# Twenty expert slots from an early table, in one program block with the attention

**Profiler page.** How to read it: one execution, slowest core, us unless ns; L and a number is a source line. 1 busy time by engine, 2 the same in 40 slices (tenths; PEclk the granted TensorE clock), 3 DMA queues, 4 the chain that set the end, 5 groups by cost and what they waited for, 6 DMA issues and landing times. The chain is left out here.

```text
span 997.0 us, 30615 instructions
## 1 busy us (share of the span) xinstructions
PE 898.0 (90%) x10700; PEld 790.0 (79%) x10700; DVE 690.6 (69%) x1811; ACT 632.7 (63%) x1234; POOL 417.8 (42%) x540
## 2 busy tenths in 40 slices
PE   3899999998999999999996059999999999999994
PEld 2688887787877877778875048999999999999994
DVE  5667788787877878878785525766666666666662
ACT  2688888787878878878874035455555555555551
POOL 5334456547556475465534501332323232323232
PEclk9799999999999999999998569999999999999997
DMA  4222122313222353233432456333333333333322
GB/s 136 70 77 86 36 85 77 109 40 124 75 83 73 122 158 106 74 138 102 135 110 95 109 212 230 56 57 55 52 50 51 49 53 49 51 50 52 51 36 24
DMA packets 61892, 84.82 MB, mean 85 GB/s; under 512 B 9872, under 2 KB 55312, under 8 KB 59568
## 3 DMA queue, kind: packets, MB, share of 16 engines
q1 hardware_dynamic: 47216, 63.98, 20.7%
q0 software_dynamic: 13296, 18.00, 11.1%
q10 hardware_dynamic: 1232, 0.88, 0.4%
HBM read 49.86 MB, written 31.92 MB: 82 GB/s over the span
## 5 line engine op out<-in xcount | busy, mean ns | idle before, releaser
L1488 POOL DMA_INDIRECT out<-yw,rb x71 | 111.8, 1575 | 308.4 <-DVE yw L1459 235.5
L1421 ACT ACTIVATE h<-s_ps,b1t,inv 128x128 f32<-128x128 f32 x288 | 107.7, 459 | 88.3 <-PE s_ps L1372 87.4
L1421 ACT ACTIVATE h<-u_ps,b1t,inv 128x128 f32<-128x128 f32 x280 | 104.6, 462 | 87.2 <-PE u_ps L1372 86.3
L1442 DVE TENSOR_SCALAR hs<-h,hsc 128x512 f16<-128x512 f32 x142 | 69.5, 489 | 121.8 <-ACT h L1421 110.5
L661 ACT ACTIVATE pt<-gen,escale 128x512 f32<-128x512 f32 x128 | 86.7, 686 | 45.6 <-PE gen L442 35.5
L1444 DVE SCALAR_TENSOR_TENSOR hs<-h,hsc,hs 128x512 f16<-128x512 f32 x142 | 106.7, 751 | 5.1
L1372 PE MATMUL s_ps<-xt,w1s 128*128 128x128 f16 x1728 | 105.7, 221 | 2.5 <-issue 1.7
L1229 POOL DMA_INDIRECT xrec<-rec,idx x64 | 79.1, 1236 | 59.1 <-DVE idx L1032 43.0
L1372 PEld LDWEIGHTS s_ps<-xt,w1s 128*128 x1728 | 100.7, 99 | 3.5 <-issue 3.0
L1386 PE MATMUL pv_ps<-w2s_sb,hs 128*128 x864 | 100.6, 273 | 0.7 <-issue 0.7
L1372 PE MATMUL u_ps<-xt,w1s 128*128 128x128 f16 x1680 | 99.7, 219 | 0.0
(11 more groups left out here) (237 smaller groups left out, 1737.2 us busy)
## 6 DMA issues: line engine op xcount, KB each, us to landing
wl<-L_ffn_W SPq DMA_DIRECT2D x16, 1024.0 KB, 5.8
rb<-xrec SPq DMA_DIRECT2D x71, 132.5 KB
w2s<-wst SPq DMA_DIRECT2D x8, 1024.0 KB
w2s_sb<-w2s SPq DMA_DIRECT2D x8, 1024.0 KB, 15.4
xin<-x SPq DMA_DIRECT2D x32, 128.0 KB, 3.5
cin<-ctx SPq DMA_DIRECT2D x32, 128.0 KB, 2.1
xres<-x SPq DMA_DIRECT2D x32, 128.0 KB
out<-x SPq DMA_DIRECT2D x32, 128.0 KB, 1.9
```

The lines of the kernel that those rows point to most:

```text
L1421: ins = act.activation(h32[n % HBANKS][:, m % HB, :], hbank[n % HBANKS][:, o:o + SLOT], ACT.Gelu, scale=inv1[:, bass.ds(ex, 1)].bitcast(F3 ...
L1488: pool.indirect_dma_start(out[:, :], bass.IndirectOffsetOnAxis(ap=rb[j][:, D + NE:D + NE + 1], axis=0), yw[s % 2][:, :], None, compute_op= ...
```

**Timings so far.**

| | us |
|---|---|
| median of three runs | 996.12 (995.37 to 998.42) |
| the profiled execution's own time | 998.81 |
| span in its profile | 997.0 |
| TensorE busy | 898.0 (90%) |
| VectorE busy | 690.6 (69%) |
| ScalarE busy | 632.7 (63%) |
| GpSimd busy | 417.8 (42%) |

**Task.**

```python
# x, ctx: 32 blocks of 128 tokens, D = 256; 16 heads of 16; 8 experts, H = 1024, top 2
def layer(x, ctx):
    q, k, v = heads(layernorm(x) @ Wq + bq), heads(ctx @ Wk + bk), heads(ctx @ Wv + bv)
    s = alpha * 4.0 * (q @ k.T) / (norm(q)[:, None] + norm(k)[None, :]) ** 2
    x = x + merge(softmax(s) @ v) @ Wo + bo
    y = layernorm(x)
    p, idx = top_k(softmax(y @ Wr), 2)
    w = p / sum(p)
    return x + sum(w[e] * (gelu(y @ W1[e] + b1[e]) @ W2[e] + b2[e]) for e in idx)
```

**Modification.** Once pairs 0 to 11 are routed (iteration 14 of the pipeline), a first table is made: of each expert's tiles that are already full, the first twenty in all become slots 0 to 19. Their records are loaded when the last context rows have been projected, and W2 when the last attention values are done; the second block is gone, and the slots follow the attention in the same programs. Pair 15's projection, norm, logits, choice, counts and scatters are put between the first slots. A second table, after slot 7, gives the other 51 slots. Record transposes go through one PSUM bank (`gen1`) instead of two, ten record buffers stand in place of eight, the two queues' padding stores are now on one, and the stores of pair 15's `x1` are issued by ScalarE.

```diff
+SOON = 20
+SOON_PAIR = 11
...
         def ranks(p)
+                if p in (SOON_PAIR, NP - 1):
+                    ins = pe.matmul(g[:, 4 * NE:5 * NE], ones_b[:, :], acc_cnt[:, :], start=True, stop=True)
+                if p == SOON_PAIR:
+                    ins = pe.matmul(g[:, 5 * NE:6 * NE], ones_f[:, :], b1ss[:, :], start=True, stop=True)
...
         def positions(p)        # VectorE
+                if p == SOON_PAIR:
+                    soon_tables()
+            def soon_tables():
+                step(dve.tensor_copy(tiles_i[:, :], cnt_f[:, :]))
+                step(dve.tensor_scalar(tiles_i[:, :], tiles_i[:, :], SLOT.bit_length() - 1, None, ALU.logical_shift_right))
...
+                step(dve.tensor_scalar(ends[:, :], ends[:, :], float(SOON), None, ALU.min))
...
+                slots(0, SOON, ends, taken).then_inc(sig("soon"), 1)
...
         sync_program
+            sp.wait_ge(*at("soon", 1))
+            sp.wait_ge(*dma("scat", 4 * (SOON_PAIR + 1)))
+            for b in range(2):
+                sp.wait_ge(*at(f"v{b}", NP))
+            for s in range(U - 1):
+                load_records(s)
+            store_w2(NP - 1)
+            sp.wait_ge(*at("pv3", NP))
+            for e in range(NE - 1):
+                load_w2(e)
...
+            for s in range(U - 1, SOON):
+                load_records(s)
+            sp.wait_ge(*at("cnt_i", 1))
...
+            sp.wait_ge(*at("tables", 1))
+            for s in range(SOON, NSLOT):
+                load_records(s)
...
         tensor_program, behind the attention's loop
+            project_out(0, NP - 1)
+            heads_back(1, NP - 1)
+            for s in range(3):
+                turn_records(s)
+            experts = [expert_of(pe, s) for s in range(3)]
+            first_product(0, experts[0])
+            turn_on(1, NP - 1)
+            first_product(1, experts[1])
+            project_out(1, NP - 1)
+            turn_y(0, NP - 1)
+            for s in range(NSLOT):
+                if s + 3 < NSLOT:
+                    turn_records(s + 3)
+                if s + 2 < NSLOT:
+                    first_product(s + 2, experts[2])
+                if s == 0:
+                    logits(0, NP - 1)
+                    turn_y(1, NP - 1)
+                if s == 1:
+                    logits(1, NP - 1)
+                if s == 4:
+                    ranks(NP - 1)
...
+                second_product(s, experts[0], ...)
...
         vector_program, behind the attention's loop (the scales now come ahead of this)
+            residual(0, NP - 1)
+            heads_back(1, NP - 1)
+            take_records(0)
+            take_records(1)
...
+            split_hidden(0, experts[0])
+            take_records(2)
+            residual(1, NP - 1)
+            split_hidden(1, experts[1])
+            for s in range(NSLOT):
...
+                weigh(s, experts[0])
+                if s == 1:
+                    choose(NP - 1)
+                if s == 2:
+                    counts(NP - 1)
+                if s == 5:
+                    shares(NP - 1)
+                if s == 6:
+                    positions(NP - 1)
+                if s == 7:
+                    last_tables()
...
         gpsimd_program, behind the attention's loop
+            for b in range(2):
+                norm_again(b, NP - 1)
+            for b in range(2):
+                record_low(b, NP - 1)
+            for s in range(NSLOT):
+                add(s)
+                if 5 <= s < 9:
+                    for i in range(2):
+                        scatter(s - 5, i, NP - 1)
```

More of the change, by code:

```diff
@@ L143, in turn, with bank_free @@
     def turn(what, p):
-        return gen[place[what, p] % 3]
-    def turn_free(what, p):
-        i = place[what, p] - 3
+        return gen[bank_of[place[what, p]]]
+    def bank_free(bank, end):
+        i = max(i for i in range(end) if bank_of[i] == bank)
         return at(turns[i][2], turns[i][3])
     def pe_turn(pe, what, p):
-        if place[what, p] >= 3:
-            pe.wait_ge(*turn_free(what, p))
+        i = place[what, p]
+        if bank_of[i] in bank_of[:i]:
+            pe.wait_ge(*bank_free(bank_of[i], i))
@@ L153, in pe_turn @@
         return turn(what, p)
+    wo_sb = alloc(ctx, "wo_sb", [P, DC, D], F32)
+    wr_sb = alloc(ctx, "wr_sb", [P, DC, NE], F32)
+    bop = alloc(ctx, "bop", [RROWS, D], BF16)
+    escale = alloc(ctx, "escale", [P, 1], F32)
+    idf = alloc(ctx, "idf", [P, P], F32)
+    idb = alloc(ctx, "idb", [P, P], BF16)
+    lstrict = alloc(ctx, "lstrict", [P, P], BF16)
+    rank8 = alloc(ctx, "rank8", [P, 4, NE], F32)
+    padrec = alloc(ctx, "padrec", [P, REC], I32)
+    mhalf = alloc(ctx, "mhalf", [P, 1], F32)
@@ new lines, in build @@
+    io8 = alloc(ctx, "io8", [P, 4, NE], I32)
+    tok = alloc(ctx, "tok", [P, 1], I32)
+    osb = alloc(ctx, "osb", [P, 512], F32)
+    rz = alloc(ctx, "rz", [P, 4, 4], F32)
+    on = alloc(ctx, "on", [P, D], F32)
+    ot = alloc(ctx, "ot", [P, DC, P], F32)
+    xres, x1, xn2 = [[alloc(ctx, f"{name}{b}", [P, D], F32) for b in range(2)] for name in ("xres", "x1", "xn2")]
+    xn2t = alloc(ctx, "xn2t", [P, DC, P], F32)
+    rec = [alloc(ctx, f"rec{b}", [P, 4, REC], I32) for b in range(2)]
+    r = {k: alloc(ctx, f"r_{k}", [P, 4, NE], F32)
+         for k in ("l", "q", "eq", "v", "oh1", "oh2", "w1", "w2", "pos", "m1", "m2")}
@@ new lines, in build @@
+    rs = {k: alloc(ctx, f"rs_{k}", [P, 4], F32)
+          for k in ("l1", "l2", "d", "e", "vm", "sm", "v1", "v2", "pos1", "pos2")}
+    hot = alloc(ctx, "hot", [P, 4, NE], BF16)
+    acc2 = alloc(ctx, "acc2", [P, 4, NE], BF16)
+    idx = alloc(ctx, "idx", [P, 2, 4], I32)
+    b1ss = alloc(ctx, "b1ss", [P, NE], F32)
+    lm_bufs = [[alloc(ctx, f"lm{b}_{k}", [P, w], F32) for k, w in (("st6", 6), ("mv", 2), ("var", 1), ("rstd", 1))]
+               for b in range(2)]
+    taken = alloc(ctx, "taken", [P, NE], F32)
@@ L155, in build @@
+    shift = alloc(ctx, "shift", [P, NE], F32)
+    weight = alloc(ctx, "weight", [P, NE], F32)
     with ExitStack() as a:
+        pair = lambda stack, name, shape, dt: [alloc(stack, f"{name}{b}", shape, dt) for b in range(2)]
         wq_sb = alloc(a, "wq_sb", [P, DC, D], F32)
@@ L171, in build @@
         arec = alloc(a, "arec", [P, 1], I32)
-        escale = alloc(a, "escale", [P, 1], F32)
         colscale = alloc(a, "colscale", [P, 2 * NH], F32)
         signs = alloc(a, "signs", [P, 2 * NH], F32)
[L175 to L183, removed]
+        xin, xn = pair(a, "xin", [P, D], F32), pair(a, "xn", [P, D], F32)
+        cin = pair(a, "cin", [P, 2, DC, P], F32)
+        xct = pair(a, "xct", [P, DC, P], F32)
+        stats = lambda stack, name: [[alloc(stack, f"{name}{b}_{k}", [P, w], F32) for k, w in
+                                      (("st6", 6), ("mv", 2), ("var", 1), ("rstd", 1))] for b in range(2)]
+        norm_bufs = {"ln": stats(a, "ln")}
+        qk = alloc(a, "qk", [P, 2, 2 * NH, DK], F32)
+        qk2 = alloc(a, "qk2", [P, 2, 2 * NH, DK], F32)
+        qu = pair(a, "qu", [P, NH, DK], F32)
+        ku = pair(a, "ku", [P, 2, 2, 4, 2, DK], F32)
+        n2 = alloc(a, "n2", [P, 2, 2 * NH], F32)
+        na = {k: alloc(a, f"na_{k}", [P, 2, 2 * NH], I32 if k in ("mant", "ex") else F32)
+              for k in ("mant", "ex", "exf", "ln", "ah", "y", "y2", "n2y2", "rn", "coef", "r1", "r2")}
+        ar = alloc(a, "ar", [P, 2, 2, RROWS], BF16)
+        kbr = pair(a, "kbr", [RROWS, P], BF16)
+        qt, kt = pair(a, "qt", [P, 2, P], F32), pair(a, "kt", [P, 2, 2, P], F32)
+        aq = pair(a, "aq", [RROWS + NSPLIT, P], BF16)
+        uk = pair(a, "uk", [RROWS + NSPLIT, NH * P], BF16)
+        vz = pair(a, "vz", [P, 2, NH, VC], F32)
+        th, tw = pair(a, "th", [P, 1024], F32), pair(a, "tw", [P, 2, 4, P], F32)
+        tm = pair(a, "tm", [P, 8], F32)
+        mhl = pair(a, "mhl", [P, 2, 8], BF16)
+        negb = alloc(a, "negb", [P, P], BF16)
+        pt = pair(a, "pt", [P, 2, 512], F32)
         wl = alloc(a, "wl", [P, 2048], F32)
@@ L190, in build @@
         wcl = alloc(a, "wcl", [P, 1], F32)
[L192 to L205, removed]
@@ L216, in build @@
[L216 to L234, removed]
+        norm_bufs["lm"] = lm_bufs
         def weight_tile(which, ex, part):
@@ L239, in weight_tile, with slot_bcast, expert_of @@
             return wst[:, part, :]
-        def slot_bcast(t):
-            return t[0:1, :].unsqueeze(1).to_broadcast([1, NSLOT, NE])
+        def slot_bcast(t, n):
+            return t[0:1, :].unsqueeze(1).to_broadcast([1, n, NE])
+        def expert_of(eng, s):
+            if s == 0:
+                eng.wait_ge(*at("soon", 1))
+            if s == SOON:
+                eng.wait_ge(*at("tables", 1))
+            return eng.value_load(slot_e[0:1, s:s + 1], min_val=0, max_val=NE - 1)
         def sync_program(sp):
@@ L326, in sync_program @@
+            sp.wait_ge(*dma("stw", NE))
+            load_w2(NE - 1)
+            for e in range(NE):
+                sp.wait_ge(*dma(f"ldw2_{e}", 1))
```

(218 more changed lines are left out.)

358 lines of the change are left out of this document (88 added, 270 removed).

**Predicted.** Where the change acts, a waiting chain was the bound, no engine at its limit. First product 40 us sooner, less about 3 (last-pair work), 4 (VectorE in slots) and 3 us (first table): net 30 us, 966 us, range 957 to 975.

**Outcome.** Change in run time: -2.5%.

The kernel after takes 972.07 us (median of 9 runs, 967.72 to 974.43) against 997.12 us of the kernel before on the same chips (10 runs, 995.07 to 1001.0). The ratio is 0.9745, with a 95% interval of 0.9724 to 0.9767: 25 us faster. Its profiled execution took 970.22 us, with a span of 968.3 us.

What follows compares the result with a forecast made beforehand.

Steps and rivals of the forecast that it cites:

- The main cause: Before the first slots: TensorE waits 23.91 us for the first record behind routing and table; the change removes that chain.
- The first product: At the start of the slots: first slot product predicted at 545.5 us, still at low clock, 40 us sooner.
- the ten scale steps: On VectorE, ahead of the second half's heads before the first product: scale steps predicted at about 2 us.
- Last-pair work between the first products: Between the first slot products: last-pair matmuls and waits predicted to take about 3 us off the gain.
- GpSimd's eight scatters: Now ahead of the last norm; given as the reason for waits within the about 3 us between first products.
- The routing steps and the second table on VectorE: Slots 1 to 7: choice, ranks and second table, 15 us of small steps, predicted to expose about 4 us.
- the first table delays the scores of one attention pair by about 3 us: In attention: first table's VectorE operations, like the 0.74 us compare on fewer elements, delay one pair's scores about 3 us.
- the slots are bound by TensorE alone: In the slots: TensorE is the bound, 250.00 of 250 us busy at full clock.
- The strongest way to slower: VectorE's tables and routing plus the single transpose bank stall TensorE, clock low through many slots: some 1001 us; slower 0.03.

**Why the prediction was right, and which term was off.**

The prediction was 966 us, 30 us less; measured were 972.07 us, 25 us less (ratio 0.9745, interval 0.9724 to 0.9767). The main cause is the one it named: the first slots no longer wait for the last pair's routing and the table behind it. From the last head transposes to the first slot product the kernel before needed 49.40 us, the kernel after needs 11.05 us. Undoing it in steps shows what each part is worth. With the two program blocks put into one and nothing else, that stretch is 43.67 us and the kernel takes 990.66 us. With the early table and the early loads as well, but the last pair's routing still ahead of the slots, it is 29.27 us and 984.47 us. With the last pair's work between the slots, the full change, it is 11.05 us and 972.07 us. So in this order of steps half of the 25 us, 12.4 us, comes from giving TensorE slot products to do while the last pair goes through its chain of small steps; 6.5 us come from the block change, and 6.2 us net from the early table and its loads. That last part also holds the smaller changes (one transpose bank, ten record buffers, the padding on one queue, the stores by ScalarE), and no run has one of these alone. The Trainium skill's page "Perfetto Trace Analysis", section "Optimization Strategy", says to find the gaps of the engine, see what it waits for there, and make those dependencies start sooner or end faster. The trace agrees: the 23.91 us wait for a record is gone.

Point by point:

- The first product was put at 545.5 us, that is 9.2 us behind the last head transposes instead of 49.4. It came 11.05 us behind them. Of the 1.9 us that are missing, 1.3 us are the ten scale steps, which took 3.31 us instead of about 2. In the trace it stands at 551.78 us, because the attention ahead of it also ended 4.40 us later: it took 7.75 us longer (the fourth point), less 3.35 us by which this trace was ahead from its first 52 us.
- Last-pair work between the first products was to cost 3 us. It cost 1.34 us (15.04 against 13.70 us from the first product to the first second product). GpSimd's eight scatters, which now stand ahead of the last pair's norms, cost nothing: the first of these norms was done at 555.30 us, and TensorE took it at 560.80 us. That this error and that of the first point nearly cancel is luck.
- The routing steps and the second table on VectorE were to expose 4 us in the slots. They exposed 3.84 us: 387.66 us from the first second product to the end of the last, against 383.82 us. With the last pair's routing put ahead of the slots and the second table left in its place, 2.6 us of that remained, so most of it is the second table, whose steps run in one piece and hold up the copy of the next records:

```profile
610.82 0.16 DVE L1348 TENSOR_SCALAR tiles_i<-cnt_f 128x8 int32<-128x8 f32 x1
...
616.16 0.18 DVE L1244 TENSOR_SCALAR slot_e<-n_past 1x51 int32<-1x51 f32 x1
616.26 0.40 DVE L1360 COPY xt<-gen 128x512 f16<-128x512 f16 x1
```

- The step that failed is "the first table delays the scores of one attention pair by about 3 us". In the trace of the kernel after, the stretch that holds the table is 7.75 us longer than before. VectorE's steps from 477.40 to 482.23 us stand ahead of the scores and push them back:

```profile
477.40 0.16 DVE L1248 CAST tiles_i<-cnt_f 128x8 int32<-128x8 f32 x1
...
482.07 0.16 DVE L1244 TENSOR_SCALAR slot_e<-n_past 1x20 int32<-1x20 f32 x1
482.17 2.35 DVE L1275 SCALAR_TENSOR_TENSOR wst<-wl,wsc,wst 128x2048 f16<-128x2048 f32 x1
484.44 1.21 DVE L1122 SCALAR_TENSOR_TENSOR tw<-th,s_ps 128x1024 f32<-128x1024 f32 x1
```

  For this term the prediction gave the time of one of the steps, 0.74 us, and no count of them. The whole table of 71 slots took 5.82 us in the kernel before, in 15 steps, and the table of 20 slots takes 4.83 us, in 20 steps. Its first and last step in the kernel before:

```profile
559.57 0.16 DVE L1112 TENSOR_SCALAR tiles_i<-cnt_f 128x8 int32<-128x8 f32 x1
...
565.07 0.32 DVE L1127 TENSOR_SCALAR slot_e<-n_past 1x71 int32<-1x71 f32 x1
```

  With the table alone added to the kernel before, the kernel took 3.3 us longer (1000.43 us, ratio 1.0036, interval 1.0016 to 1.0056), and the same stretch was 4.9 us longer in its trace; with the last pair's routing put ahead of the slots it was 5.4 us longer, and with the table made one iteration later 5.1 us. So by the traces the term was about 2 us too small for the steps and the waits behind them; the times with the table alone, 1.6 to 5.6 us longer, cannot tell 3 from 5 us. The other 2.8 us of the 7.75 us are TensorE's clock in this one trace: after waits of 2.18 and 1.13 us TensorE ran at the low level (1.2 GHz, half of full) until about 497 us, in the kernel with the table alone only until about 490 us, and with the last pair's routing ahead of the slots, where the same waits stand, until about 491 us. The prediction had no term for this. The Trainium skill's page "TensorE: Matmul & The Clock Gate", section "Part 1: The HAM clock gate", says that idle time throttles the clock to half and that activity releases it, and that the point of transition varies between runs. The rows agree, with a granted clock of 0.83 from 470 to 500 us, of 0.94 with the table alone, and of 1.00 before.
- That the slots are bound by TensorE alone was right: 250.00 of 250 us busy from 650 to 900 us in both kernels.
- The strongest way to slower, a TensorE stalled through many slots by VectorE's tables and the single transpose bank, did not come: one stall of 1.97 us and some tenths.

Both kernels scatter over some 6 us between runs, as much as the 5 to 6 us by which the prediction missed. This scatter goes with TensorE's clock: with the blocks alone put into one, the run of 988.29 us has a mean granted clock of 0.970 and the run of 994.47 us one of 0.963, and the other kernels show the same trend. The first 52 us, where the traces differ by up to 3.9 us for the same work, differ by the clock too: it was 0.66 from 42 to 52 us in the kernel before and 1.00 in the kernel after. What decides in a run how long the clock stays low is open.

**What to carry to other kernels.**

When a phase that saturates an engine waits for the tail of a phase before it, look for the part of its input that is final long before the tail ends, and start on that; then put the tail's small steps between the pieces of the saturated phase, since here the merged block and the early start without that gave only half. Take the bookkeeping that this needs as a cost on the engine that does it, and count its steps: 20 small steps, 4.83 us in all, stood in front of a scores operation and held TensorE up for about as long as they lasted (4.9 to 5.4 us in three traces), at either of two places. And look for the clock behind a short wait: in the kernel after, TensorE waited for 3.3 us in all and then worked at half clock for about 10 us.

**What was not expected of the hardware.**

Behind two waits of TensorE of 2.18 and 1.13 us, with 0.66 us of transposes between them, the clock was at the low level: the same four transposes took 1.06 us there and 0.60 us in the kernel before. How long it then stayed low differed between traces: some 10 us in the kernel after, some 3 us with the table alone and with the last pair's routing put ahead of the slots, which have the same waits there to within 0.11 us.

The time of VectorE's small steps grows far less than their size. In the two tables, steps on 8 elements a partition took 0.16 to 0.17 us, but for one of 0.46 us; steps on 160 elements took 0.31 to 0.47 us, and on 568 elements, in the kernel before, 0.73 to 0.74 us; there only the conversion of the slot numbers, on 568 elements as well, took less, 0.45 us. The Trainium skill's page "VectorE: DVE Perf Modes", section "The TRN2 errata", says that operations that read from SBUF run slower than specified by a fixed cost for each instruction. The rows agree, in that the time does not go down with the size; so a table of 20 slots instead of 71 took 4.83 us instead of 5.82 us, and was not 3.5 times cheaper.
